# Graph attention layer: residual and target rows fetched by two transfers from the inputs in place of one from a copied table

**Profiler page.** How to read it: one execution, slowest core, us unless ns; L and a number is a source line. 1 busy time by engine, 2 the same in 40 slices (tenths; PEclk the granted TensorE clock), 3 DMA queues, 4 the chain that set the end, 5 groups by cost and what they waited for, 6 DMA issues and landing times.

```text
span 305.1 us, 4176 instructions
## 1 busy us (share of the span) xinstructions
PE 237.2 (78%) x1345; PEld 184.5 (60%) x1348; DVE 211.3 (69%) x613; ACT 166.0 (54%) x306; POOL 156.2 (51%) x189
## 2 busy tenths in 40 slices
PE   7498988973034794994899698997969989898990
PEld 6244342332012583983697597885859978787990
DVE  3555999998016884395487498697989997988111
ACT  1599999705012474673377469674547734353320
POOL 8661590000256575575458565575755475117452
PEclk9899999996555699899799899999999999979998
DMA  6999999999288454645326463554644635202110
GB/s 166 400 422 429 424 426 418 403 289 302 71 272 290 140 153 126 199 122 172 104 74 185 121 180 98 172 146 131 188 123 139 173 109 133 70 3 86 45 78 25
DMA packets 20865, 58.03 MB, mean 190 GB/s; under 512 B 4003, under 2 KB 10405, under 8 KB 18790
## 3 DMA queue, kind: packets, MB, share of 16 engines
q0 software_dynamic: 8368, 27.01, 30.3%
q1 hardware_dynamic: 11204, 28.33, 24.5%
q10 hardware_dynamic: 1266, 2.36, 2.6%
HBM read 51.39 MB, written 10.49 MB: 203 GB/s over the span
## 4 chain that ended last, share of the span: by engine, by line
PE 23%; DMA 18%; DVE 17%; POOL 14%; ACT 12%; issue 12%; another core or an unknown queue 2%; SPq 2%; POOLq 0%; ACTq 0%
DMA tab_scratch<-in_x_dram 10%; PE bank L1013 8%; POOL arena L754 8%; PE score L1004 8%; ACT arena L1209 5%; DVE arena L1669 3%; DVE logits L1671 3%; DMA arena<-kv_scratch,places 3%; PE bank L982 3%; POOL rstd_late L774 3%; DMA node_target<-in_nodemask_dram 2%; DMA tab<-tab_scratch,places 2%; DVE arena L1711 2%; POOL tab L744 2%
## 5 line engine op out<-in xcount | busy, mean ns | idle before, releaser
L754 POOL DMA_INDIRECT arena<-kv_scratch,places x79 | 77.8, 985 | 22.2 <-issue 22.2
L1013 PE MATMUL bank<-w_sb,gelu_t 128*128 128x256 f32 x256 | 64.8, 400 | 0.0
L1004 PE MATMUL score<-h_t,w_sb 128*128 128x128 f32 x512 | 63.1, 276 | 1.3 <-issue 1.3
L1004 PEld LDWEIGHTS score<-h_t,w_sb 128*128 128x128 f32 x512 | 60.4, 192 | 2.1 <-issue 1.5
L1013 PEld LDWEIGHTS bank<-w_sb,gelu_t 128*128 128x128 f32 x256 | 50.0, 202 | 6.9
L774 POOL TENSOR_TENSOR rstd_late<-var_late,minus_half 128x1 f32<-128x1 f32 (+3 forms) x23 | 17.0, 738 | 47.7 <-DVE var_late L1780 47.5
L1293 ACT ACTIVATE gelu_t<-score 128x512 f32<-128x512 f32 x32 | 19.1, 598 | 35.4 <-PE score L1004 25.0
L744 POOL DMA_INDIRECT tab<-tab_scratch,places x16 | 15.7, 978 | 39.8 <-DMA tab_scratch<-in_x_dram 35.5
L861 PE MATMUL bank<-tab,arena 128*128 128x512 f32 x64 | 30.1, 620 | 1.8 <-ACT arena L1200 1.6
L1669 DVE TENSOR_TENSOR arena<-arena,score 128x1024 f32<-128x1024 f32 (+3 forms) x22 | 24.4, 1108 | 0.9 <-PE score L967 0.5
L1671 DVE TENSOR_REDUCE logits<-arena 128x32 f32<-128x1024 f32 (+3 forms) x22 | 24.4, 1111 | 0.8
(11 more groups left out here) (147 smaller groups left out, 428.9 us busy)
## 6 DMA issues: line engine op xcount, KB each, us to landing
arena<-in_adj_dram SPq DMA_DIRECT2D x6, 1024.0 KB, 11.3
w_sb<-in_adj_dram SPq DMA_DIRECT2D x6, 1024.0 KB, 13.1
kv_scratch<-arena SPq DMA_DIRECT2D x5, 512.0 KB, 9.7
tab<-in_x_dram SPq DMA_DIRECT2D x4, 512.0 KB, 11.4
own_t<-in_adj_dram SPq DMA_DIRECT2D x2, 1024.0 KB, 14.3
gelu_t<-in_adj_dram SPq DMA_DIRECT2D x2, 1024.0 KB, 13.7
tab_scratch<-in_L_gnn_h_target_dram SPq DMA_DIRECT2D x1, 2048.0 KB, 26.0
tab_scratch<-in_x_dram SPq DMA_DIRECT2D x1, 2048.0 KB, 30.9
```

The costliest lines, as they stand in the source:

```text
L754: pool.indirect_dma_start(kv_ring[:, ring_at[m] + j, :], None, kv_dram[:, :], at).then_inc(gathered[m][piece], 16)
L1004: mm = pe.matmul(hid_ps[(2 * n + half) % 2][:, f % 4 * P:(f % 4 + 1) * P], w1_sb[:, k, f * P:(f + 1) * P], h2_t[:, n % 2, k, :], start=(k ...
L1013: pe.matmul(ff_ps[:, 0:D], gelu_t[:, n % 2, f, :], w2_sb[:, f, :], start=(f == 0), stop=False, skip_group_check=True)
```

**Old kernel.**

| what | value |
|---|---|
| median of 3 runs | 307.09 us (306.92 to 307.17) |
| the profiled execution: own time / span | 306.96 us / 305.1 us |
| busy: PE, DVE, ACT, POOL | 237.2, 211.3, 166.0, 156.2 us |
| gathers from `kv_scratch` (L754) | 79, mean 985 ns of POOL |
| gathers from `tab_scratch` (L744) | 16, mean 978 ns of POOL |
| `rstd_late` powers on POOL (L774) waited for DVE | 47.5 us in 18 waits |
| moved by DMA | 58.03 MB |
| granted PE clock, 77 to 100 us | 0.50 |

**Computes.**

```python
hs = layer_norm(x, ln1);  ht = layer_norm(h_target, ln1)      # rows masked by nodemask
q = (ht @ Wq + bq) / sqrt(HD);  k = hs @ Wk + bk;  v = hs @ Wv + bv
probs = softmax(where(adj != 0, q @ k.T, -1e30))              # per head
ht = ht + (probs @ v) @ Wo + bo
ht = layer_norm(ht, ln2)
y  = ht + gelu(ht @ W1) @ W2
out = layernorm(x + y)
```

**Change tried.** The table and its two copies are gone. Each tile's rows of h_target are gathered straight from the input into the first half of its `tab` buffer, and its rows of x by a second indirect transfer, later in the list (`X_AT` gives the place), into the second half; `add_x` waits for that one. One pair of the lead's gathers changes places. SyncE issues the ln2 columns before Wq, and the late weights as soon as the last adjacency tile is marked, without waiting for a gather.

```diff
@@ -121,7 +121,6 @@
 
         kv_dram = nc.dram_tensor("kv_scratch", (N + 1, KV), F32).ap()
         q_dram = nc.dram_tensor("q_scratch", (N, D), F32).ap()
-        tab_dram = nc.dram_tensor("tab_scratch", (N, TAB), F32).ap()
         ctx_dram = nc.dram_tensor("ctx_scratch", (N, D), F32).ap()
 
         ident = sb("ident", [P, P])
@@ -296,7 +295,6 @@
         x_loaded = [sem(f"x_loaded{c}") for c in range(CHUNKS)]
         node_loaded = sem("node_loaded")
         adj_loaded = [sem(f"adj_loaded{r}") for r in range(AR)]
-        rows_copied = sem("rows_copied")
         const_step = sem("const_step")
         ident_ready = sem("ident_ready")
         const_ready = sem("const_ready")
@@ -352,7 +350,7 @@
 
         gathered = [[sem(f"gathered{m}_{a}") for a, _ in pieces_of(m)] for m in range(TILES)]
         own_gathered = [sem(f"own_gathered{r}") for r in range(OWN_RING)]
-        rows_loaded = [sem(f"rows_loaded{r}") for r in range(OWN_RING)]
+        x_gathered = [sem(f"x_gathered{r}") for r in range(OWN_RING)]
         score_step = sem("score_step")
         shifted = sem("shifted")
         exp_done = sem("exp_done")
@@ -478,20 +476,27 @@
 
 
 
-        ROOT = "root"
-        lead_fetches = [(0, -1), (0, 0), (0, 1), (1, -1), (ROOT, 0), (2, -1), (1, 0), (ROOT, 1), (1, 1), (3, -1), (ROOT, 2),
+        ROOT, RESIDUAL = "root", -2
+        X_AT = [0, 0, 3, 4, 10, 13, 18, 20, 29, 31, 39, 44, 49, 54, 60, 66]
+        lead_fetches = [(0, -1), (0, 0), (0, 1), (1, -1), (ROOT, 0), (1, 0), (2, -1), (ROOT, 1), (1, 1), (3, -1), (ROOT, 2),
                         (2, 0), (2, 1), (4, -1), (ROOT, 3), (3, 0), (ROOT, "res"), (3, 1), (ROOT, 4), (3, 2)]
         rows_to_fetch = [row for row in lead_fetches if row[0] != ROOT]
         edge_rows_left = [(m, j) for m in range(TILES) for j in range(SLOTS[ORDER[m]]) if (m, j) not in rows_to_fetch]
         for k, row in enumerate(edge_rows_left):
+            rows_to_fetch += [(m, RESIDUAL) for m, ahead in enumerate(X_AT) if ahead == k]
             rows_to_fetch += [(LEAD + o, -1) for o, ahead in enumerate(OWN_AT) if ahead == k] + [row]
 
         def fetches_of(step):
 
-            begin = ROWS_BY[step - 1][1] if step else 0
-            lead_rows = len(rows_to_fetch) - len(edge_rows_left) - len(OWN_AT)
+            lead_rows = len(rows_to_fetch) - len(edge_rows_left) - len(OWN_AT) - len(X_AT)
             some = rows_to_fetch[lead_rows:]
-            return some[begin:ROWS_BY[step][0]], some[ROWS_BY[step][0]:ROWS_BY[step][1]]
+            other = [k + 1 for k, row in enumerate(some) if row[1] != RESIDUAL]
+
+            def upto(count):
+                return other[count - 1] if count else 0
+
+            begin = upto(ROWS_BY[step - 1][1]) if step else 0
+            return some[begin:upto(ROWS_BY[step][0])], some[upto(ROWS_BY[step][0]):upto(ROWS_BY[step][1])]
 
 
 
@@ -584,16 +589,13 @@
                 load_adj(t)
             for t in range(12, TILES):
                 load_adj(t)
+            for w, a in enumerate((ln2_scale, ln2_bias)):
+                sp.dma_start(ln2_col[:, w, :], a.rearrange("(k p) -> p k", p=P),
+                             allow_slow_non_contiguous=True).then_inc(late_loaded, 16)
             sp.dma_start(wq_sb[:, :, :], Wq.rearrange("(k p) n -> p k n", p=P)).then_inc(wq_loaded, 16)
             for t in range(0, TILES - 6, 2):
                 save_kv(sp, t)
-            for w, a in enumerate((h_target, x)):
-                sp.dma_start(tab_dram[:, w * D:(w + 1) * D], a[:, :]).then_inc(rows_copied, 16)
-            for w, a in enumerate((ln2_scale, ln2_bias)):
-                sp.dma_start(ln2_col[:, w, :], a.rearrange("(k p) -> p k", p=P),
-                             allow_slow_non_contiguous=True).then_inc(late_loaded, 16)
             wait_marked(sp, TILES - 1)
-            sp.wait_ge(own_gathered[0], 16)
             for dst, a in ((wo_sb, Wo), (w1_sb, W1), (w2_sb, W2)):
                 sp.dma_start(dst[:, :, :], a.rearrange("(k p) n -> p k n", p=P)).then_inc(late_loaded, 16)
 
@@ -645,7 +647,6 @@
             for r in range(YR):
                 sp.wait_ge(y_saved[r], 16 * (TILES // YR))
             sp.wait_ge(kv_saved, 16 * TILES // 2)
-            sp.wait_ge(rows_copied, 32)
             sp.wait_ge(mean_saved, 16)
 
 
@@ -732,16 +733,20 @@
             def fetch(m, j):
 
                 i = ORDER[m]
-                col = col_of[i] + (0 if j < 0 else 2 + j)
+                col = col_of[i] + (0 if j in (-1, RESIDUAL) else 2 + j)
                 at = bass.IndirectOffsetOnAxis(ap=places[:, col:col + 1], axis=0)
-                if j < 0:
+                if j == -1:
                     if m >= OWN_RING:
                         pool.wait_ge(centred, group_of["own", m - OWN_RING] + 1)
-                    if m == 0:
-                        pool.wait_ge(rows_copied, 32)
                     if m >= TR:
                         pool.wait_ge(y_sum_ready, m - TR + 1)
-                    pool.indirect_dma_start(tab[:, m % TR, :], None, tab_dram[:, :], at).then_inc(own_gathered[m % OWN_RING], 16)
+                    pool.indirect_dma_start(tab[:, m % TR, 0:D], None, h_target[:, :], at).then_inc(own_gathered[m % OWN_RING], 16)
+                elif j == RESIDUAL:
+                    if m >= OWN_RING:
+                        pool.wait_ge(y_sum_ready, m - OWN_RING + 1)
+                    if m >= TR:
+                        pool.wait_ge(y_sum_ready, m - TR + 1)
+                    pool.indirect_dma_start(tab[:, m % TR, D:TAB], None, x[:, :], at).then_inc(x_gathered[m % OWN_RING], 16)
                 else:
                     if (m, j) == (0, 0):
                         pool.wait_ge(kv_saved, 16 * TILES // 2)
@@ -765,7 +770,8 @@
                     pool.wait_ge(own_turned, o - TR + 1)
                 else:
                     pool.wait_ge(y_sum_ready, o - TR - TILES + 1)
-                pool.dma_start(tab[:, r, :], tab_dram[t * P:(t + 1) * P, :]).then_inc(rows_loaded[o % OWN_RING], 16)
+                pool.dma_start(tab[:, r, 0:D], h_target[t * P:(t + 1) * P, :]).then_inc(own_gathered[o % OWN_RING], 16)
+                pool.dma_start(tab[:, r, D:TAB], x[t * P:(t + 1) * P, :]).then_inc(own_gathered[o % OWN_RING], 16)
 
             def rsqrt_group(key):
                 g = group_at[key]
@@ -1740,6 +1746,8 @@
 
             def add_x(n):
                 dve.wait_ge(ff_ready, n + 1)
+                if n < TILES:
+                    dve.wait_ge(x_gathered[n % OWN_RING], 16 * (n // OWN_RING + 1))
                 if n >= 2:
                     dve.wait_ge(y_ready, n - 1)
                 dve.scalar_tensor_tensor(out=y_sum[:, n % 2, :], in0=ff_ps[:, 0:D], scalar=node_of(n),
@@ -1749,7 +1757,8 @@
                 if o < TILES:
                     dve.wait_ge(own_gathered[o % OWN_RING], 16 * (o // OWN_RING + 1))
                 else:
-                    dve.wait_ge(rows_loaded[o % OWN_RING], 16 * ((o - TILES) // OWN_RING + 1))
+                    dve.wait_ge(own_gathered[o % OWN_RING],
+                                16 * (TILES // OWN_RING) + 32 * ((o - TILES) // OWN_RING + 1))
 
             stats_taken = 0
 
```

**Estimate beforehand.** Transfers bound the kernel between edge listing and first steps; behind 200 us TensorE and VectorE set the pace. -4.0 - 2.0 + 1.2 + 1.3 + 0.3 = -3.2 us, from 307.1 to 303.9, range 300.6 to 307.0.

**Effect.**

| | before | changed |
|---|---|---|
| median of 10 runs | 306.69 us | 321.85 us (318.28 to 324.53) |
| the profiled execution: own time / span | 306.96 / 305.1 us | 322.72 / 320.9 us |
| POOL busy | 156.2 us | 171.1 us |
| moved by DMA | 58.03 MB | 53.84 MB |

A forecast was written before the change was run, and what follows sets the result against it.

The forecast's parts named there:

- The gain by the missing copy into the table: In the lead, the first own-row gather goes at about 77.1 us instead of 81.10, not awaiting x's copy: 4.0 us gained.
- The gain by loading the late weights earlier: In the lead, the second own-row gather takes about 3.7 us, not 7.28, without weights filling the queues: 2.0 us counted.
- Three gathers of x ahead of the power of step 0: On POOL in step 0, three more gathers take 3.75 us against 2.52 of idle: 1.2 us lost.
- one ahead of step 3's: On POOL in step 3, one more gather precedes a power that already follows a gather without idle time: 1.3 us lost.
- The failed step: In the other steps, POOL's some 2.5 us of idle before its power holds one or two gathers each; 0.3 us lost.
- The strongest way to the other side: In POOL's steps, later gathers delay the variance; seven of 16 cost 8.8 us against 6.0 gained: 309.9 us; slower 0.12.

**Why the prediction was wrong.**

**The main cause.** The change is 15 us slower because it puts 16 more indirect gathers into GpSimd's list, and each costs 1.2 to 1.5 us of the kernel's time, by which runs are compared. With 16 such gathers added to the kernel before and nothing else changed, the time rose from 305.39 to 328.85 us (1.47 us each). With the rows of x brought by plain transfers of SyncE in place of the gathers, the changed kernel took 301.71 us, faster than before and 20.1 us faster than the change (1.26 us for each gather). How a gather costs this is told by the trace: in 7 of the 16 tiles (5 before the change) TensorE's output projection is over by its records 2.0 to 8.4 us before VectorE starts on the result, and in six of the seven VectorE starts 1.3 to 2.2 us after GpSimd has ended a run of gathers 0.30 us apart (for one step: projection over at 134.88 us, last gather over at 141.08, reader at 143.24). There ScalarE's reading of the hidden layer is released at the same moment. Each further gather in such a run should move that moment by its own 1.25 us. That the gathers cause the loss is shown by the runs; that they do it by way of these late signals is read from the traces.

**The gain by the missing copy into the table, 4.0 us:** right, GpSimd's first gather of own rows went 3.7 us earlier (77.42 for 81.10).

**The gain by loading the late weights earlier, 2.0 us:** there was such a gain, and it was larger. GpSimd's second gather of own rows took 3.2 us to its reader instead of 7.3, and the end of the lead (GpSimd's last power before the steps) stood 7.5 us earlier, not 6.0. No run moved the weights alone, so how much of it they gave is not shown.

**Three gathers of x ahead of the power of step 0, the first, lose 1.2 us, one ahead of step 3's 1.3 us** (the power is the reciprocal square root that GpSimd computes once in a step)**:** both were more; step 0 lost 2.7 (from 7.5 ahead to 4.8 ahead), step 3 lost 2.7 (from 0.6 ahead to 2.1 behind).

**The failed step: that in the other steps GpSimd's idle time of some 2.5 us before its power holds the one or two gathers that each gets, at a cost of 0.3 us in all.** This was the wrong term: from step 0 to the end the kernel fell back by 20.4 us where I had allowed 1.6 (the 1.3 of step 3 and this 0.3). I read GpSimd's 2.5 us of idle time ahead of each power as room. It was the other way round: the wait was for VectorE, VectorE waited for TensorE's signal, and the signal mostly came only after GpSimd's own run of gathers. After the change the idle time was still there (3.1 us at 144.18, 3.0 us at 234.91). The hint stood in the profile before: of the 22.8 us that VectorE waited for the output projection, 14.0 us in five waits had no releaser in the trace, with TensorE's record over for 3.2 to 5.5 us.

**The strongest way to the other side, that later gathers land later for VectorE and so delay the variance, giving 309.9 us:** the direction came true, the mechanism did not. With a memset of nearly the same time (1.11 us) in the place of each gather, the kernel took 301.97 us against 301.71 without. That is a net value, as the memsets also broke up the runs of the other gathers.

**Rivals that fell.** The volume of the extra transfers: with 64-byte rows gathered in place of 1 KB rows (and the residual by plain transfers) the kernel took 323.17 us (before on that chip: 307.08). A wait for the rows of x: VectorE's sum that adds them waited for TensorE (14.0 us) and ScalarE (3.8 us) in the changed kernel's list of waits, and 2.3 us with no releaser, never for their transfer. GpSimd's waits for other engines ahead of its gathers of x: the 64-byte gathers had none and cost as much. TensorE's fetching of its instructions: both kernels have 13 packets of together 0.21 MB on one of the two instruction queues; the Trainium skill, page "Runtime: NRT & Kernel Launch", section "Instruction fetch mechanics", has each engine refill its stream in blocks of 16 KiB through a DMA queue, and 0.21 MB in 13 packets agrees. It is the same number in both, and the memset kernel, with the same 13, ran at 301.97 us. In the changed kernel no packet of either instruction queue moved between 214 and 238 us, yet there the projection whose record ends at 228.58 was read only at 233.97.

**What comes on top.** TensorE stood still more often and was granted the lower level of its clock more often in two stretches: the mean granted clock of the stretch from 100 to 155 us was 0.90 before and 0.82 after, of that from 200 to 250 us 1.00 and 0.90 (from 155 to 200 us it was 0.96 in both, from 250 to 300 us 0.97), where 0.5 is the level of 1.2 GHz and 1.0 that of 2.4. TensorE's busy time for the same 1345 matmuls rose from 237.2 to 244.7 us. In the first stretch TensorE was busy for 43.4 of 55 us before and 38.5 after. This may be the difference between the 1.25 us of a gather and the 1.44 us by which the powers fell back for each (23.1 us for 16); no run shows it.

**Left open.** By what path a run of indirect transfers holds TensorE's signals; whether it is the signal that is late or TensorE's work itself that ends later than its record says (by the profile's own legend the ends of matmuls are modelled, and TensorE issued haltingly before it stood still, with 1.15 us of idle ahead of one matmul); whether GpSimd's issuing or the number of rows in flight counts; why some signals come through before the run has ended (one between the seventh and the eighth gather of eight, at 173.00 us); how long a break must be to let them through (33 memsets of about 0.1 us did nothing: 323.19 us; 24 of 0.53 us brought the kernel to 318.60 us, likely a gain over the change and clearly one over the short memsets), and why some steps have no late signal at all.

**What to carry to other kernels.**

Idle time of an engine is slack only if what ends it does not depend on that engine's own work: follow the wait back, and be wary where the producer's record ended long before its reader began and the releaser is unknown. Where GpSimd issues long runs of indirect transfers beside TensorE work whose results are awaited, count each as its full issue time on the critical path, and do not split one gather into two: a gather of 2 KB rows took GpSimd 978 ns, one of 1 KB rows 971. Plain transfers on SyncE's queue, where the rows lie together, were free here. GpSimd compute of a microsecond between gathers was free as well, in sum.

**What the runs showed of the hardware.**

- The cost of an indirect gather of 128 rows did not fall with its width: 0.95 us of GpSimd for rows of 64 bytes and of 1 KB, and with 16 of them the kernel was 16 us slower than before (64 bytes, 323.17 against 307.08) and 15 us slower (1 KB, the changed kernel), each net of the gain of the earlier lead.
- TensorE's work was seen by VectorE and ScalarE up to 8.4 and 9.5 us after the end of its records (which is modelled) while GpSimd issued gathers 0.30 us apart, by VectorE mostly 1.3 to 2.2 us behind the run's end.
- With a memset of 128x1200 bf16 on GpSimd (1.12 us) in the midst of such a run, a late signal came through 0.9 us after the memset's start. Sixteen of them cost the kernel nothing in sum (301.97 against 301.71 us).
